# Six instead of five source tiles with denominators through ScalarE and accumulating DMAs, in an eight-head graph attention

## The edit

The list of summed tiles becomes six, other ones; GpSimd issues a fifth add a round; and ScalarE's work on the next head's features is cut in six parts.

```diff
@@ -1215,7 +1215,7 @@
     C = HT * 32
     W = 3
     U = 2 * H
-    SUMMED = [2, 6, 10, 14, 18]
+    SUMMED = [1, 5, 9, 13, 17, 21]
     with ExitStack() as ctx:
         first = ctx.enter_context(ExitStack())
 
@@ -1600,6 +1600,7 @@
                 add_scaled(u, 4)
                 for k in tiles[1:2]:
                     root(k)
+                add_scaled(u, 5)
 
             def store_z(t):
                 pool.wait_ge(z_ready, t + 1)
@@ -1686,7 +1687,7 @@
                 act.wait_ge(fold_outs[1][b], 32)
             for u in range(1, U):
                 tiles = list(first_half_tiles(u))
-                cuts = [0, 6, 13, 13, 19, T]
+                cuts = [0, 5, 11, 11, 16, 21, T]
                 for i in range(len(SUMMED)):
                     scale_weights(u, i)
                     if u + 1 < H and cuts[i + 1] > cuts[i]:
```

## What the kernel has to compute

```python
g = (h @ W_lin.T).reshape(n, 8, 64)
el, er = einsum('nhd,d->nh', g, a_l), einsum('nhd,d->nh', g, a_r)
e = el[:, None, :] + er[None, :, :]
e = where(e >= 0, e, 0.2 * e)
e = where((adj_mat == 0)[:, :, None], -inf, e)
a = softmax(e, axis=1)
attn_res = einsum('ijh,jhf->ihf', a, g)
x = layernorm(x + attn_res.reshape(n, 512))
```

## Baseline

| what | value |
|---|---|
| time, median of 3 runs | 2340.9 us (2338.4 to 2342.66) |
| the profiled execution: its own time, its span | 2338.57 us, 2336.8 us |
| TensorE (PE) busy | 2291.8 us (98%) |
| VectorE (DVE) busy | 1815.2 us (78%) |
| ScalarE (ACT) busy | 771.0 us (33%) |
| attention products, L1526 | 9384 records, 978.8 to 1821.7 us |
| VectorE's weight tiles, L1417 | 416, 1.94 us each |
| TensorE's granted clock | 0.996 of full |

### Its profile

One profiled execution on the slowest core, in us unless ns is written; L12 is line 12 of the kernel. 1 busy time (PEld: TensorE's weight loads), 2 busy tenths in 40 slices (PEclk: granted clock), 3 DMA queues, 4 the chain that ended last, 5 costly groups with the idle time before them and its releaser, 6 DMA issues.

```text
span 2336.8 us, 42132 instructions
## 1 busy us (share of the span) xinstructions
PE 2291.8 (98%) x17961; PEld 1452.5 (62%) x17961; DVE 1815.2 (78%) x2241; ACT 771.0 (33%) x1879; POOL 162.9 (7%) x219
## 2 busy tenths in 40 slices
PE   8999999999999999999999999999999999999998
PEld 6666799999999984333333333333333344687776
DVE  7997688888889989799999999999999742023323
ACT  5776501222223333213333312334322201333333
POOL 0001000000000000000000000122210210000000
PEclk9999999999999999999999999999999999999999
DMA  9999210111111126304444444566553882111221
GB/s 310 333 348 285 78 30 28 35 34 37 33 36 38 43 55 113 97 25 88 99 95 93 91 96 100 113 140 133 123 130 73 237 225 77 41 55 59 82 76 63
DMA packets 261837, 248.11 MB, mean 106 GB/s; under 512 B 194144, under 2 KB 196632, under 8 KB 261267
## 3 DMA queue, kind: packets, MB, share of 16 engines
q1 hardware_dynamic: 221155, 151.31, 23.3%
q0 software_dynamic: 14672, 68.17, 13.7%
q10 hardware_dynamic: 25824, 25.96, 3.5%
HBM read 135.06 MB, written 48.13 MB: 78 GB/s over the span
## 4 chain that ended last, share of the span: by engine, by line
PE 40%; DVE 9%; DMA 5%; issue 2%; SPq 1%; ACT 1%; POOL 0%; POOLq 0%; DVEq 0%; ACTq 0%; PEldq 0%
PE a_acc L1526 21%; PE a_acc L1565 9%; DVE a_wgt L1417 7%; PE a_acc L1552 4%; DMA a_w_nb<-a_wgt 3%; PE a_pz L1565 3%; PE a_pz L1539 2%; ACT a_wgt L1644 1%; DVE a_turned L1397 1%; SPq L92 1%; DMA shared<-x 1%; PE a_acc L1520 0%; DMA l_zres<-z 0%; DMA hbuf<-x 0%; SPq L1337 0%
## 5 line engine op out<-in xcount | busy, mean ns | idle before, releaser
L1526 PE MATMUL a_acc<-a_wgt,hbuf 128*32 128x416 f32 x9384 | 831.6, 513 | 8.5 <-DVE a_wgt L1417 7.1
L1526 PEld LDWEIGHTS a_acc<-a_wgt,hbuf 128*32 128x32 f32 x9384 | 298.9, 110 | 538.6 <-issue 451.3
L1160 PE MATMUL a_acc<-hbuf,a_wgt 128*128 128x129 f32 x5408 | 605.8, 275 | 2.1 <-DVE a_wgt L1125 2.1
L1160 PEld LDWEIGHTS a_acc<-hbuf,a_wgt 128*128 128x128 f32 x5408 | 605.6, 192 | 2.5 <-DVE a_wgt L1125 2.5
L1125 DVE SCALAR_TENSOR_TENSOR a_wgt<-shared,f_factors,adjT 128x512 f32<-128x512 f32 (+1 forms) x728 | 505.5, 712 | 60.1 <-PE a_acc L1160 6.2
L1417 DVE SCALAR_TENSOR_TENSOR a_wgt<-shared,f_factors,adjT 128x1664 f32<-128x1664 f32 x208 | 393.6, 1943 | 14.9 <-ACT a_wgt L1644 5.7
L1417 DVE SCALAR_TENSOR_TENSOR a_wgt<-a_rho_b,f_factors,adjT 128x1664 f32<-128x1664 f32 x208 | 392.2, 1942 | 14.1 <-ACT a_wgt L1644 6.7
L1565 PE MATMUL a_acc<-l_parts,l_cols 128*128 128x512 f32 x1040 | 255.1, 394 | 4.6 <-DVE shared L1480 1.7
L1565 PEld LDWEIGHTS a_acc<-l_parts,l_cols 128*128 128x128 f32 x1040 | 194.4, 188 | 53.6 <-issue 4.1
L1644 ACT ACTIVATE a_wgt<-a_wgt,f_factors 128x1664 f32<-128x1664 f32 x60 | 101.1, 1684 | 335.2 <-DVE a_wgt L1417 167.9
L1733 ACT CAST l_cols<-adjT 128x512 fp32r<-128x512 uint8 (+1 forms) x208 | 112.2, 541 | 205.7 <-PE a_acc L1565 107.1
(11 more groups left out here) (205 smaller groups left out, 1689.9 us busy)
## 6 DMA issues: line engine op xcount, KB each, us to landing
a_w_nb<-a_wgt POOLq DMA_DIRECT2D x60, 832.0 KB, 6.6
shared<-in_adj_dram SPq DMA_DIRECT2D x25, 556.0 KB
l_rest<-in_adj_dram SPq DMA_DIRECT2D x25, 556.0 KB
l_rest<-in_adj_dram SPq DMA_DIRECT2D x25, 551.5 KB
x<-l_x POOLq DMA_DIRECT2D x26, 256.0 KB, 5.0
a_xin<-x ACTq DMA_DIRECT2D x26, 256.0 KB, 2.7
x<-a_xin ACTq DMA_DIRECT2D x26, 256.0 KB, 2.0
p_xin<-x SPq DMA_DIRECT2D x104, 64.0 KB, 2.7
```

The lines of the kernel that those rows point to most:

```text
L1160: last = nc.tensor.matmul(bank[m][:, (i - i0) * (d + 1):(i - i0 + 1) * (d + 1)], wgt[n % W][:, i * P:(i + 1) * P], h[:, j, head, :], start ...
L1526: last = nc.tensor.matmul(acc[u % 2][k][32 * g:32 * g + 32, :].rearrange("p (t c) -> p t c", c=32), weights[k], streams[:, :, 32 * g:32 * ...
```

## Timing with the edit

Change in run time: +2.6%.

The change made the kernel slower: 2401.57 us against 2341.78 us (medians of four runs each), a ratio of 1.0258 with a 95% interval of 1.0240 to 1.0277. The profiled execution took 2394.6 us, its span is 2392.8 us.

What follows compares the result with a forecast made beforehand. TensorE sets the pace before the change; afterwards it was to wait for the serial chain of adds. The chain's 49 us and 4 us for layer norms, added to the kernel before, gave 2394 us, between 2372 and 2414.

Steps and rivals of the forecast that it cites:

- TensorE gives at most 10.6 us: On TensorE: one denominator group of 0.705 us fewer in each of 15 heads, saving 10.6 us at most.
- A round becomes 11.5 us + 5 links of 8.78 us = 55.4 us, in all 49 us more: Chain of adds through `scaled`: TensorE waits for the sum, so a head takes 55.4 us in place of 52.17 us.
- Four microseconds more for the layer norms of rounds 9 to 13: Heads with layer-norm tiles: ScalarE's work between fifth and sixth scaling and one more GpSimd root add 4 us.
- The other side: Links under 7.9 us, landings near 5.6 us: the sum is hidden, about 2331 us; chance of faster 0.04.
- 49 + 4 us: The two predicted additions to the kernel's time: 49 us from the longer chain, 4 us from heads with layer-norm tiles.
- the middle, 2394 us: The predicted time of the whole changed kernel, in a range of 2372 to 2414 us; chance of slower 0.93.

## Looking back

### Why the prediction was right on the sum, and which terms were off

The main cause is the serial chain of accumulating DMAs. A sixth summed tile makes five adds in a row through one buffer, and each can begin only when the one before has landed. A link of the chain goes from the start of one of ScalarE's scalings to the start of the next. With whole adds and no layer-norm roots on GpSimd the kernel took 2391.7 us (1.0221 of the kernel before); with half the columns in each add, landing in 4.1 us in place of 6.6 us, and nothing else changed, it took 2325.4 us (0.9941). The difference, 2.8% or about 66 us, is what the length of the adds costs. With half adds alone, roots in place, rounds 2 to 8, which have no layer norms, took 51.47 us each in place of 54.61 us. With the sixth tile alone taken out and the new places kept, it took 2338.1 us (0.9992), so neither the places nor the earlier start cost anything.

Point by point, the prediction said:

- *TensorE gives at most 10.6 us.* Right: with half adds and no roots, plain rounds took 51.47 us against 52.17 us, 0.70 us less, which is 10.5 us over 15 rounds. The changed kernel never sees this gain, because TensorE now waits for the adds.
- *A round becomes 11.5 us + 5 links of 8.78 us = 55.4 us, in all 49 us more.* Right in mechanism, too large in size. In rounds 2 to 8 the first link began after 11.36 us and the round took 54.61 us on average, so a link was (54.61 - 11.36) / 5 = 8.65 us; these rounds lost 2.3 us each and not 3.25 us. The 8.78 us were the mean of two links of one round, and a link varies from 8.1 to 9.7 us in the rounds without layer norms. The first of the five is not set by a landing: it ended with VectorE's tile and took 8.9 us with half adds as well, where the others took 7.45 us.
- *Four microseconds more for the layer norms of rounds 9 to 13.* This is the step that failed. These five rounds lost 35.3 us, where the chain at 2.3 us a round makes 11.6 us: the term was about 24 us. The prediction named ScalarE's work between the fifth and the sixth scaling and GpSimd's extra root, but allowed less than a microsecond a round for both. The link from the fifth to the sixth scaling was 9.6 to 11.6 us in rounds 9 to 12, and 16.9 us in round 13, where GpSimd's root was held for 14.4 us with an add queued behind it. The last add of that round then took 11.2 us to land, beside four loads issued by SyncE at 1753.9 to 1759.1 us.
- *The other side: links shrink to the tiles' spacing and the kernel takes 2331 us.* They did not here; when they were made to, by half adds and no roots, it took 2325 us.

So 49 + 4 us stood for a measured 60 us: the chain was over-estimated and the layer norms were under-estimated, and the two errors partly cancelled. That the middle, 2394 us, lay only 8 us too low is in that part luck.

Why the links must stand in a row: the Trainium skill, "DMA: Bandwidth & Descriptors", section "Rules for kernel authors", says that an accumulating DMA reads its destination and writes it later, so that another accumulate's write in between is lost, and that one should wait for the earlier DMA's semaphore. No run here overlapped two adds.

Why the root was held: in the changed kernel's trace all roots of 6 us and more ended 0.4 us after VectorE's run of weight tiles broke, up to 14.4 us after they began. The Trainium skill, "SBUF — State Buffer", section "Who interferes with whom", says that a VectorE instruction with two SBUF inputs contends with a GpSimd instruction that reads SBUF, that the ports they share are an exclusive lock, and that issue order decides which of the two blocks. The weight tile's instruction has two such inputs, and the trace agrees as to the hold; but it lasted through as many as seven more weight tiles, not just one. Other roots, such as one of 1.75 us at 1511.23 us, went through in the middle of a run. Of the first roots of the five rounds, two ended where VectorE paused for the fifth scaling (6.5 us each, rounds 10 and 12), two went through within a run (0.6 and 2.2 us), and that of round 13 was held for 14.4 us.

How the layer norms' loss divides, from the changed kernel's trace: its rounds 9 to 13 took 25.8 us more than five of its own plain rounds (54.61 us). Of these, 15.2 us lie in the links from the fifth to the sixth scaling (57.3 us in all), 5.5 us between the last scaling and the den_sum product, mostly behind the slow landing of round 13, and 5.0 us between the den_sum product and the second scaling of rounds 11 to 13, where TensorE's granted clock was 0.59 to 0.71 after its wait for the adds. With the roots left out the links from the fifth to the sixth scaling came to 44.3 us, so 13 us of them were the roots and about 2 us the rest, ScalarE's own work among it. These rounds gained only 9 us by it, because their beginnings and ends took 4.7 us more in that run.

What stays open: why some roots went through at once, why the granted clock fell after some of TensorE's waits and not after others of the same length, and why the last landing of round 13 was slow. Moving the layer norms behind the sixth scaling gave 13 us back, but delayed the next round's first scaling.

### What to carry to other kernels

When work is taken off the busiest engine and given to a helper path, sum that path's links from the last free start to the moment its result is needed: here 3.5 us of slack and a start 2.1 us earlier stood against one more link of 8.7 us, so the gain of 0.7 us a round could not show. Price the rounds in which other work stands inside the chain on their own, and look there for queued instructions behind one that can be held. Shortening one link need not help: with half-sized adds the layer-norm rounds became longer, 313.9 us in place of 298.8 us, because VectorE no longer paused for the fifth scaling, and GpSimd's roots were held for up to 15.2 us.

### What the runs showed of the hardware

- Halving an accumulating DMA of 832 KB brought its landing from 6.6 us to 4.1 us, not to half; from these two, if the rest grows with the bytes, an estimate of its fixed part is 2 x 4.1 - 6.6 = 1.6 us. Beside other loads one landing took 11.2 us.
- A GpSimd operation on 128 numbers lasted up to 15.2 us while VectorE ran without a break. Others took 0.55 to 2.2 us, some where VectorE stood idle and some inside its runs (0.69 us at 1626.34 us, in VectorE's run from 1622.78 to 1630.32 us).
- After TensorE had waited 7.74 us, its next 24 records took 4.39 us in place of 2.30 us. The granted clock of that stretch (busy times as in the windows above) was 0.50, which is the lower of TensorE's two levels, 1.2 GHz:

```profile
1757.30:1761.60 4.30, 4.30 (x24) 0.99 (x24) 3.66 (x2) 0.00 (x0) 0.00 (x0) 0.50 0.90 221
```
